# psi_b added to the y rows on VectorE, z evicted by a ScalarE copy

### What does this kernel compute?

```python
for l in range(3):
    m = relu(concatenate([x[dst], x[src]], -1) @ psi_w[l] + psi_b[l])
    agg = segment_sum(m, dst, n) * inv_deg
    x = relu(concatenate([x, agg], -1) @ phi_w[l] + phi_b[l]) + x
return x @ dp_w + dp_b      # then x + this, and a layernorm
```

### What does the change do?

ScalarE's copy of the y rows in layers 0 and 1 goes; VectorE evicts them, adding psi_b of the next layer, at the head of its loop body. In layers 1 and 2 z is then evicted without a bias, by ScalarE, ahead of its agg_b copy. Layer 0, whose y table comes from an earlier phase, keeps VectorE's biased z eviction.

```diff
@@ layer_scalar
+                if l > 0 and i.live():
+                    act.wait_ge(g_z, i.n(base + 1))
+                    wait(act, g_u, i.n(base - 1))
+                    nc.scalar.copy(z_b[:, i.slot(2), :], wide[0][:, 0:BS]).then_inc(g_zev, 1)
                 if k.live():
                     act.wait_ge(g_agg, k.n(base + 1))
...
-                if y.live() and not last_layer:
-                    act.wait_ge(g_y, y.n(base + 1))
-                    wait(act, g_yo[y.slot(UNROLL)], (y.use(UNROLL) + turns[y.slot(UNROLL)]) * 16 * len(PARTS))
-                    nc.scalar.copy(yrow_b[:, y.slot(UNROLL), :, :].rearrange("p c d -> p (c d)"), bank[2 + y.slot(2)][0:CP, :]).then_inc(g_yev, 1)
-            walk(act, body, BATCHES, 7 if last_layer else 4)
+            walk(act, body, BATCHES, 7 if last_layer else 3)
@@ layer_vector
+                y = i.back(5)
+                if y.live() and not last_layer:
+                    dve.wait_ge(g_y, y.n(base + 1))
+                    wait(dve, g_yo[y.slot(UNROLL)], (y.use(UNROLL) + turns[y.slot(UNROLL)]) * 16 * len(PARTS))
+                    v.tensor_tensor(yrow_b[:, y.slot(UNROLL), :, :], bank[2 + y.slot(2)][0:CP, :].rearrange("p (c d) -> p c d", d=D),
+                                    psi_b_bc[0:CP, l + 1, :].unsqueeze(1).broadcast_to([CP, CT, D]), ALU.add).then_inc(g_yev, 1)
                 if i.live():
                     slot_one_hot(dve, i, dl_in, g_u, g_slot1h, base, uses(3, l))
+                if l == 0 and i.live():
                     dve.wait_ge(g_z, i.n(base + 1))
                     v.tensor_tensor(z_b[:, i.slot(2), :].rearrange("p (k d) -> p k d", k=K), wide[0][:, 0:BS].rearrange("p (k d) -> p k d", k=K),
                                     psi_b_bc[:, l, :].unsqueeze(1).broadcast_to([WIN, K, D]), ALU.add).then_inc(g_zev, 1)
...
-            walk(dve, body, BATCHES, 6 if last_layer else 3, reach=UNROLL - 1, short=1)
+            walk(dve, body, BATCHES, 6 if last_layer else 5, reach=UNROLL - 1, short=1)
```

### What did one profiled run look like?

How to read it: one execution, slowest core, us unless ns; L and a number is a source line. 1 busy time by engine, 2 the same in 40 slices (tenths; PEclk the granted TensorE clock), 3 DMA queues, 4 the chain that set the end, 5 groups by cost and what they waited for, 6 DMA issues and landing times.

```text
span 3031.7 us, 72406 instructions
## 1 busy us (share of the span) xinstructions
PE 2848.8 (94%) x19061; PEld 2363.9 (78%) x19061; DVE 2287.0 (75%) x5961; ACT 1740.1 (57%) x3463; POOL 1942.4 (64%) x1901
## 2 busy tenths in 40 slices
PE   5869999999999988999999989999999899999997
PEld 5657777777777757888888878888888788777786
DVE  6148898889889866666666656666666699999997
ACT  2437887878788863444444434444444377666666
POOL 1057755555555207777777767777777677777775
PEclk9979999999999998999999999999999999999999
DMA  8976766666666547888788768888787688777786
GB/s 273 373 219 173 205 191 184 186 188 192 184 192 190 147 115 211 233 234 230 231 232 231 213 194 232 232 233 232 224 233 228 176 236 231 214 210 213 214 221 166
DMA packets 641853, 645.28 MB, mean 213 GB/s; under 512 B 75050, under 2 KB 534336, under 8 KB 641578
## 3 DMA queue, kind: packets, MB, share of 16 engines
q1 hardware_dynamic: 528016, 493.30, 54.9%
q0 software_dynamic: 61936, 124.72, 17.2%
q10 hardware_dynamic: 51744, 25.70, 2.8%
HBM read 411.58 MB, written 231.83 MB: 212 GB/s over the span
## 4 chain that ended last, share of the span: by engine, by line
POOL 45%; PE 29%; issue 16%; DMA 5%; DVE 1%; POOLq 1%; SPq 1%; ACT 1%; ACTq 0%; DVEq 0%
POOL rows_b L1398 44%; DMA hs_table<-hs_out 4%; PE bank L1008 3%; PE bank L1024 3%; PE bank L1039 3%; PE bank L999 3%; PE bank L1014 3%; PE bank L1018 3%; PE bank L988 3%; PE bank L993 3%; PE bank L989 3%; PE bank L1035 2%; POOL frows_b L970 1%; PE bank L477 0%; DMA frows_b<-hs_table,fidx_b 0%
## 5 line engine op out<-in xcount | busy, mean ns | idle before, releaser
L1398 POOL DMA_INDIRECT rows_b<-y_table,idx_b x1416 | 1404.4, 992 | 590.7 <-issue 429.6
L970 POOL DMA_INDIRECT frows_b<-hs_table,fidx_b x472 | 528.5, 1120 | 429.4 <-DVE fpre_b L1176 186.5
L1606 DVE TENSOR_TENSOR pre_b<-bank,rows_b 128x512 f32<-128x512 f32 x354 | 243.9, 689 | 345.4 <-issue 220.9
L1503 PE MATMUL bank<-z_b,to_slot 128*128 128x128 f32 x2832 | 387.9, 280 | 45.8 <-DVE pre_b L1606 44.5
L1495 PE MATMUL bank<-psi_dst_s,xt_b 128*128 128x128 f32 x2832 | 381.5, 278 | 30.1 <-DMA xt_b<-xT 14.7
L1556 ACT COPY agg_b<-bank 128x424 f32<-128x424 f32 x354 | 179.4, 507 | 389.2 <-PE bank L1511 381.1
L1600 DVE TENSOR_SCALAR to_node<-iota_row,dloc_c,invdeg_c 128x128 f32<-128x128 f32 x1416 | 398.6, 367 | 0.0
L1503 PEld LDWEIGHTS bank<-z_b,to_slot 128*128 128x128 f32 x2832 | 347.3, 193 | 65.0 <-issue 56.2
L1560 ACT ACTIVATE relu_b<-bank,phi_b_col 128x424 f32<-128x424 f32 x354 | 217.5, 614 | 291.8 <-PE bank L1519 291.8
L1511 PE MATMUL bank<-to_node,m_b 128*128 128x128 f32 x2832 | 374.9, 275 | 3.6 <-ACT m_b L1564 3.6
L1495 PEld LDWEIGHTS bank<-psi_dst_s,xt_b 128*128 128x128 f32 x2832 | 350.9, 195 | 32.4 <-issue 26.9
(11 more groups left out here) (158 smaller groups left out, 4793.0 us busy)
## 6 DMA issues: line engine op xcount, KB each, us to landing
dl_b<-dloc_d SPq DMA_DIRECT2D x354, 256.0 KB
xt_b<-xT SPq DMA_DIRECT2D x354, 212.0 KB, 3.7
xT<-xnew_b SPq DMA_DIRECT2D x236, 212.0 KB
y_table<-yrow_b SPq DMA_DIRECT2D x236, 192.0 KB
fdl_b<-dloc_d SPq DMA_DIRECT2D x118, 256.0 KB, 3.9
xt_in<-in_xT SPq DMA_DIRECT2D x98, 256.0 KB, 4.9
hs_table<-hs_out ACTq DMA_DIRECT2D x98, 256.0 KB, 6.8
fx_b<-in_xT SPq DMA_DIRECT2D x118, 212.0 KB, 3.3
```

The costliest lines, as they stand in the source:

```text
L970: nc.gpsimd.indirect_dma_start(frows_b[:, i.slot(AHEAD), k, :], None, hs_table, bass.IndirectOffsetOnAxis(ap=fidx_b[:, i.slot(AHEAD), k:k ...
L1398: nc.gpsimd.indirect_dma_start(rows_b[:, i.slot(UNROLL), k, :], None, table, bass.IndirectOffsetOnAxis(ap=idx_b[:, i.slot(UNROLL), k:k + 1 ...
L1503: last = nc.tensor.matmul(wide[1][:, b * D:(b + 1) * D], to_slot[:, j.slot(2), b * SLOTS:(b + 1) * SLOTS], z_b[:, j.slot(2), b * D:(b + 1) ...
L1606: v.tensor_tensor(pre_b[:, j.slot(2), :], wide[1][:, 0:K * D], rows_b[:, j.slot(UNROLL), :, :].rearrange("p k d -> p (k d)"), ALU.add).the ...
```

### How long did it take before?

| what | value |
|---|---|
| median time (three runs) | 3045.96 us (3032.41 to 3053.35) |
| the profiled execution: time, span | 3033.48 us, 3031.7 us |
| busy: PE, DVE, ACT, POOL | 2848.8, 2287.0, 1740.1, 1942.4 us |
| chain that ended last | POOL 45%, PE 29%, issue 16% |
| z eviction on DVE, L1589, x354 | 241.2 us, mean 681 ns |
| y rows copied on ACT, L1568, 106x512, 79 of them between 1300 and 1700 us | 45.1 us, mean 571 ns |
| gathers of rows, POOL, L1398, x1416 | 1404.4 us, mean 992 ns |

### Faster or slower?

Change in run time: +3.6%.

The changed kernel takes 3152.31 us (median of 5 runs, 3148.66 to 3157.3) against 3045.96 us before: ratio 1.036, 95% interval 1.0329 to 1.0392. It is 106 us slower.

A forecast was written before the change was run, and what follows sets the result against it. GpSimd's gathers and TensorE were taken to set the pace in layers 0 and 1, GpSimd in layer 2. The sum was 3046 + 25 (layers 0 and 1) - 10 (layer 2) = about 3060 us, 8 in 10 between 3005 and 3110.

The forecast's parts named there:

- GpSimd and TensorE to be level in layer 0: Layer 0 (layer 1 alike): gathers with their gaps take 5.08 us a batch, TensorE's 36 matmuls about 5.02 us.
- GpSimd alone to lead in layer 2: Layer 2: gathers of 1.06 us make 5.44 us a batch, TensorE is busy 5.17, and VectorE follows GpSimd.
- ScalarE and VectorE swap work off the path: Layer 0: VectorE gains about 0.68 us a batch, ScalarE loses 0.57; layer 1 swaps operations; layer 2 moves work to ScalarE.
- the add pushes to_slot into the next gather: Layers 0 and 1: the add ahead of to_slot moves it from 1549.01 to 1549.69, 0.11 us into the next gather.
- if a quarter of 236 batches are stretched by 0.42 us, that costs 25 us: Layers 0 and 1: the cost of to_slot starting within a gather, put at 25 us for both layers.
- the example that stood for it: A gather in which to_slot starts 0.07 us after it takes 1.37 us; one starting after to_slot's end takes 0.95.
- 10 us back: Layer 2: z leaves behind to_slot, whose place stays, so most stretch stays; 10 us gained of 118 x 0.36 = 42 at most.
- The strongest way to the other side: Layer 2: without z, to_slot and GpSimd drift apart; all 42 us return, nothing is lost before, and the time is 3004 us.

### Why was the prediction right in part of its mechanism and wrong in its size?

**The cause of the slowdown.** The layers run at the pace of GpSimd, which issues four indirect gathers a batch without a pause, and the change made those gathers longer: 1522.7 us in all instead of 1404.4, 118 us more, as much as the three layers grew together (46.6 + 44.8 + 26.9 us). They are longer because some of VectorE's operations whose inputs and output lie in SBUF hold a gather off (to_slot above all; xnew_b and to_node by their timing), and the change moved them against the gathers. In layers 0 and 1 the new y add stands right ahead of to_slot, and a gather that begins in the add waits until to_slot has ended: 174 gathers, 1.47 us in the mean instead of 0.945. With to_slot all but left out and the y add in its place the kernel took 3021.5 us, and layers 0 and 1 605 us each instead of 647. With the y add moved behind to_slot, no work left out, it took 3089 us instead of 3152. Layer 2 lost 26.9 us through z's leaving VectorE: with z put back there it took 638.0 us instead of 659.7.

**What bounds the layers.** The prediction took GpSimd and TensorE to be level in layer 0 (5.08 and 5.02 us a batch) and GpSimd alone to lead in layer 2. That held, and GpSimd leads everywhere now: in layer 0 TensorE is busy 375 of 400 us, where it had 395. That ScalarE and VectorE swap work off the path also held; the freed 0.57 us of ScalarE a batch bought nothing.

**Where to_slot falls.** The prediction said that the add pushes to_slot into the next gather. That is what happens, but not how often or how far. The term that failed in size is "if a quarter of 236 batches are stretched by 0.42 us, that costs 25 us". Layers 0 and 1 lost 91.4 us. The 174 long gathers are one in nearly three batches of four, with 0.5 to 0.55 us each; for the quarter no reason was given. Two things were missed. The prediction watched to_slot's start alone; but every gather that begins from 0.17 us after the y add's start is caught, and a few from 0.11 us, well before to_slot begins, so the span of starts that are caught is longer. And the example that stood for it, 0.07 us between a gather's start and to_slot's, gives a short case (1.37 us): a gather that begins early in the add takes up to 1.79 us.

**Layer 2.** The prediction counted 10 us back there, but layer 2 lost 26.9 us. It kept to_slot's place and rightly expected most of its stretch to stay: what the gathers that begin in fsum or to_slot take over 0.945 us each went from 36 to 29 us, so 7 us did come back. What it put at nothing was what stood behind z. With z gone to_node and the next batch's xnew_b fall upon other gathers: the excess of those that begin in to_node went from 3 to 24 us, and of those that begin in xnew_b or in fshift just ahead of it from 3 to 17 us. With z of layer 2 put back on VectorE alone that layer took 638.0 us instead of 659.7. Freed VectorE time was worth less than nothing, since VectorE only waited longer for gathered rows.

**The strongest way to the other side,** all of 42 us back in layer 2 and nothing lost before, did not come: no layer got faster. The predicted 3060 us and its upper end of 3110 us were both too low for the measured 3152.

**A theory that fell on the way.** The first explanation was that to_slot and to_node hold GpSimd because of their form with one SBUF input. With to_slot made by a two-input operation the kernel took 3180 us (one run) instead of 3152, and the gathers caught in the y add ended 1.50 us after to_slot's start instead of 1.29, as to_slot was 0.20 us longer. Both forms hold, each for its length.

The Trainium skill, page "SBUF — State Buffer", section "Who interferes with whom", states that VectorE and GpSimd share one pair of SBUF ports, which one of them holds for a whole instruction while the other is blocked, and that whoever issues first gets it. The trace agrees in that a gather caught in the y add ends 0.81 us after to_slot has ended, wherever in the span it began; it shows no issue times, but those gathers began up to 0.4 us before to_slot did and were blocked all the same. The same section says that a tensor_tensor with two SBUF inputs contends with GpSimd instructions that read SBUF and not with those that only write it, and infers that it does not hold up descriptor generation. Here the gathers, whose indices (idx_b) lie in SBUF, were held by a two-input to_slot until it had ended (143 of 143), so a tensor_tensor can hold up a gather; which part of the gather is held no run here shows.

What stays open is why a gather that begins in the y add, with to_slot behind it, is already held before to_slot starts. The rows show that it is so and when it ends; no run here shows the mechanism. An operation on SBUF behind is not enough: in layer 0 of the changed kernel the 5 gathers that began 0.20 to 0.55 us into z, with to_node behind it, took 0.94 to 0.95 us. Why layer 0 kept 22 us of its loss with the y add moved behind to_slot was read from the trace only: 33 gathers over 1.1 us begin in the add, with z ahead of it and to_node behind, and more begin in xnew_b (36, before 9).

### What carries over to other kernels?

Where GpSimd issues gathers without a pause and sets the pace, count a VectorE change not by VectorE's time but by where the operations that hold gathers (here to_slot, xnew_b and to_node, all from SBUF to SBUF) fall upon them: look at the mean of the gather group by layer before and after, and at the start of each gather against the start and end of the operations beside it. The y add, which reads PSUM, cost nothing by itself here (60 of 60 gathers undisturbed), but such an operation can move one that holds, or stand ahead of it and lengthen the time in which a gather is caught. Taking work off an engine that only waits for such gathers need not gain anything and can make them longer, as it did in layer 2.

### What did the runs show of the hardware that was not expected?

- A gather's length is almost fixed by its place: 0.94 to 0.95 us undisturbed, and, caught in a y add with to_slot behind it, up to 1.79 us, with an end that lies within 0.01 us of to_slot's start plus 1.29 us in all 174 cases that begin 0.17 to 0.68 us into the add.
- The order matters, not only the overlap: xnew_b ahead of to_slot lets a caught gather go as xnew_b ends, so that the gather ends 0.90 us after to_slot's start; the y add, which holds none by itself (60 of 60 at 0.94 to 0.95 us), keeps it until to_slot has ended.
- Operations that are 0.20 us longer but off the path (the two-input to_slot) cost 28 us in one run; its three layers grew by 30 us together, and so did their gathers.
- Working on SBUF is not enough to hold a gather: the 47 that began in fstats in layer 2 took at most 0.95 us.
